# A graph layer on one core: nodes laid out in pairs, and two of four chunks of a product done in whole fp32

**Profiler page.** The page is one execution under the profiler, slowest core; times in us unless marked ns, Lnnn a source line. Parts: engine busy times, 40 slices in busy tenths (PEclk is TensorE's granted clock), DMA queues, the critical chain, the costliest instruction groups (busy, mean ns, idle before and its releaser), DMA issues.

```text
span 246.8 us, 4859 instructions
## 1 busy us (share of the span) xinstructions
PE 214.6 (87%) x934; PEld 160.8 (65%) x934; DVE 207.2 (84%) x428; ACT 165.8 (67%) x463; POOL 181.0 (73%) x192
## 2 busy tenths in 40 slices
PE   0398099799999999999999999999999999999930
PEld 0154068468686878787787778787878687877820
DVE  0226268899999999999999999999999999999761
ACT  2227262978869696859694969687885969593601
POOL 3001388797969899969898898989996989796110
PEclk9999869999999999999999999999999999999995
DMA  6999999998999998999999998999899999701011
GB/s 136 191 214 200 195 206 193 201 166 190 186 223 187 213 207 180 195 223 198 169 216 201 222 192 197 201 217 206 184 186 229 189 202 195 130 0 43 3 44 42
DMA packets 63015, 43.01 MB, mean 174 GB/s; under 512 B 4192, under 2 KB 54752, under 8 KB 63008
## 3 DMA queue, kind: packets, MB, share of 16 engines
q1 hardware_dynamic: 62880, 42.68, 93.5%
q0 software_dynamic: 128, 0.26, 0.5%
HBM read 38.73 MB, written 4.19 MB: 174 GB/s over the span
## 4 chain that ended last, share of the span: by engine, by line
PE 38%; SPq 20%; DMA 12%; issue 11%; DVE 8%; ACT 7%; POOLq 0%; DVEq 0%; ACTq 0%
SPq L202 17%; DMA xs<-in_x_dram 8%; PE rel_ps L657 6%; DMA blocks<-in_adj_dram 5%; PE rel_ps L658 4%; PE rel_ps L659 4%; PE y_ps L657 3%; DVE best L422 3%; PE y_ps L659 3%; PE y_ps L658 3%; PE z_ps L658 3%; PE z_ps L659 3%; PE z_ps L657 3%; PE rel_ps L741 2%; ACT a_hi L257 2%
## 5 line engine op out<-in xcount | busy, mean ns | idle before, releaser
L550 POOL TENSOR_TENSOR a_lo<-a,a_hi 128x512 fp32r<-128x512 f32 x60 | 76.3, 1293 | 1.6 <-ACT a_hi L257 1.6
L375 DVE STREAM_TRANSPOSE at<-blocks 128x512 f32<-128x512 f32 x64 | 44.0, 692 | 14.3 <-DMA blocks<-in_adj_dram 14.3
L267 ACT ACTIVATE at_hi<-at 128x512 fp32r<-128x512 f32 x64 | 40.9, 640 | 2.9 <-DVE at L375 2.9
L257 ACT ACTIVATE a_hi<-a 128x512 fp32r<-128x512 f32 x64 | 39.5, 617 | 4.8 <-DMA a<-in_adj_dram 4.8
L557 POOL TENSOR_TENSOR at_lo<-at,at_hi 128x512 fp32r<-128x512 f32 x30 | 38.2, 1295 | 1.4 <-ACT at_hi L267 1.4
L564 POOL TENSOR_TENSOR x_lo<-xs,x_hi 128x512 fp32r<-128x512 f32 x15 | 21.2, 1415 | 21.3 <-ACT x_hi L277 21.3
L277 ACT ACTIVATE x_hi<-xs 128x512 fp32r<-128x512 f32 x15 | 9.5, 632 | 39.8 <-DMA xs<-in_x_dram 39.8
L425 DVE TENSOR_TENSOR best<-rel_ps,best 128x512 f32<-128x512 f32 x48 | 32.9, 685 | 2.8 <-PE rel_ps L741 1.6
L285 ACT ACTIVATE o<-t,shift,rstd 128x128 f32<-128x128 f32 x62 | 25.7, 483 | 12.9 <-DVE shift L468 12.6
L594 POOL TENSOR_TENSOR rstd<-var_eps,neg_half 128x4 f32<-128x4 f32 x16 | 16.3, 1021 | 14.1 <-DVE var_eps L462 14.1
L657 PE MATMUL y_ps<-at_hi,x_hi 128*128 128x512 f32 x60 | 26.3, 438 | 0.0
(11 more groups left out here) (74 smaller groups left out, 510.2 us busy)
## 6 DMA issues: line engine op xcount, KB each, us to landing
a<-in_adj_dram SPq DMA_DIRECT2D x64, 256.0 KB, 4.8
blocks<-in_adj_dram SPq DMA_DIRECT2D x64, 256.0 KB, 8.3
xs<-in_x_dram SPq DMA_DIRECT2D x64, 64.0 KB, 6.1
out_dram<-o SPq DMA_DIRECT2D x64, 64.0 KB, 2.7
w<-in_w_dram SPq DMA_DIRECT2D x1, 448.0 KB, 10.8
bias<-in_b_dram SPq DMA_DIRECT2D x4, 64.0 KB, 5.8
tables<-in_tables_dram POOLq DMA_DIRECT2D x1, 194.5 KB, 4.0
w_edge<-in_w_dram POOLq DMA_DIRECT2D x1, 56.0 KB, 5.4
```

The lines of the kernel that those rows point to most:

```text
L257: act.activation(a_hi[odd][:, j, :], a[odd][:, j, :], ACT.Copy, accum_out=sums[odd][:, j:j + 1]).then_inc(a_hi_done, 1)
L267: act.activation(at_hi[odd][:, k, :], at[odd][:, k, :], ACT.Copy, accum_out=sums[odd][:, C + k:C + k + 1]).then_inc(at_hi_done, 1)
L375: dve.transpose(at[odd][:, k, :], blocks[odd][:, :, k * Q:(k + 1) * Q]).then_inc(at_tr, 1)
L550: pool.tensor_tensor(a_lo[odd][:, j, :], a[odd][:, j, :], a_hi[odd][:, j, :].bitcast(F32), ALU.subtract).then_inc(a_lo_done, 1)
```

**Timings so far.**

| | before |
|---|---|
| device time, median of 3 (range) | 248.16 us (247.84 to 248.35) |
| span of the profiled execution | 246.8 us |
| TensorE matmul busy (PE) | 214.6 us (87%) |
| VectorE busy (DVE) | 207.2 us (84%) |
| ScalarE busy (ACT) | 165.8 us (67%) |
| GpSimd busy (POOL) | 181.0 us (73%) |
| share of the 16 transfer engines taken by the main queue | 93.5% |
| moved | 43.01 MB, mean 174 GB/s |

**Task.**

```python
def layer(x, A1, A2, W, W_edges, b):          # A1 = A2 = adj, 512 x 512 per graph
    shifted = jnp.roll(eye, 1, axis=0)              # eye: (16, 512, 512); the roll goes over graphs
    A = jnp.stack([A1, A2, shifted, A1.T, A2.T, shifted.T, eye])         # .T within each graph
    HW = jnp.einsum('bnf,rfo->rbno', x, W[:, :F]) + jnp.einsum('rd,rdo->ro', W_edges, W[:, F:])[:, None, None, :]
    AHW = jnp.einsum('rbnm,rbmo->rbno', A, HW)
    return jnp.max(AHW, axis=0) + b
out = layernorm(x + layer(x, adj, adj, W, W_edges, b))   # over the last axis, eps 1e-5
```

**Change tried.** Node numbers are split as (h, k, e) with e = 2 and k = 4: a chunk k holds the pairs of nodes 8h + 2k + e, and lies over all 128 partitions in the order (h, e). Before, a chunk held four runs of 32 nodes, one run in each quarter of the partitions. The loads of x, of `a` and of the bias and the stores now go by chunk, each over all partitions, where they went by quarter of the partitions. The loads of the blocks stay as they were. The copies that go between node order and chunk order on ScalarE and VectorE, and the VectorE transposes, now read or write pairs of elements. In y, chunks 0 and 1 are multiplied as whole float32 tiles, one `matmul` call each in place of three, and the two VectorE subtractions that made their `_lo` parts are gone; ScalarE still writes their `_hi` parts, and sums their rows as it does so. The diff, cut to its core:

```diff
-ON_VECTOR, ON_GPSIMD = (0, 1), (2, 3)
+WHOLE, ON_GPSIMD = (0, 1), (2, 3)
...
-    x_d = x.rearrange("g (q k c) f -> g q c k f", q=4, c=Q)
-    adj_d = adj.rearrange("g (q k c) m -> g q c k m", q=4, c=Q)
-    out_d = out.rearrange("g (q k c) f -> g q c k f", q=4, c=Q)
-    bias_d = b.rearrange("(q k c) o -> q c k o", q=4, c=Q)
+    x_d = x.rearrange("g (h k e) f -> g k h e f", k=C, e=2)
+    adj_d = adj.rearrange("g (h k e) m -> g k h e m", k=C, e=2)
+    out_d = out.rearrange("g (h k e) f -> g k h e f", k=C, e=2)
+    bias_d = b.rearrange("(h k e) o -> k h e o", k=C, e=2)
     blocks_d = adj.rearrange("g (i r) (q m) -> g q r i m", r=Q, q=4)
...
+        def in_chunks(tile):
+            return tile[:].rearrange("p (h k e) -> p k h e", k=C, e=2)
+        def chunks_of(tile):
+            return tile[:].rearrange("p (k h e) -> p k h e", k=C, e=2)
...
-            def four(dst, src, s):
+            def by_quadrant(dst, src, s):
                 for q in range(4):
                     sp.dma_start(dst[q * Q:(q + 1) * Q], src[q]).then_inc(s, 16)
+            def by_chunk(dst, src, s):
+                for k in range(C):
+                    sp.dma_start(dst[:, k, :], src[k]).then_inc(s, 16)
...
-                four(a[odd], adj_d[graph], a_in[odd])
+                by_chunk(a[odd], adj_d[graph], a_in[odd])
...
-                four(xs[odd], x_d[graph], x_in[odd])
+                by_chunk(xs[odd], x_d[graph], x_in[odd])
...
-                for q in range(4):
-                    sp.dma_start(out_d[graph][q], o[odd][q * Q:(q + 1) * Q]).then_inc(stored[odd], 16)
+                for k in range(C):
+                    sp.dma_start(out_d[graph][k], o[odd][:, k, :]).then_inc(stored[odd], 16)
...
-                act.activation(xt_hi[odd][:], xt_ps[:], ACT.Copy).then_inc(xt_hi_done, 1)
+                act.activation(in_chunks(xt_hi[odd]), chunks_of(xt_ps), ACT.Copy).then_inc(xt_hi_done, 1)
...
-                    act.activation(sum_rows[:].rearrange("p (q k c) -> p k q c", q=4, k=C)[:, k],
-                                   misc_ps[:, 0:P].rearrange("p (q c) -> p q c", q=4), ACT.Copy,
+                    act.activation(in_chunks(sum_rows)[:, k], misc_ps[:, 0:P].rearrange("p (h e) -> p h e", e=2), ACT.Copy,
...
-                    after(dve, at_lo_v, len(ON_VECTOR) * (g - 2))
...
-                dve.transpose(at[odd][:, k, :], blocks[odd][:, :, k * Q:(k + 1) * Q]).then_inc(at_tr, 1)
-
-            def split_at(half, odd, k):
-                g = 2 * half + odd
-                dve.wait_ge(at_hi_done, C * g + k + 1)
-                after(dve, y_mm, g - 1)
-                dve.tensor_tensor(at_lo[odd][:, k, :], at[odd][:, k, :], at_hi[odd][:, k, :].bitcast(F32),
-                                  ALU.subtract).then_inc(at_lo_v, 1)
+                dve.transpose(at[odd][:, k, :], blocks[odd][:].rearrange("p i (h k e) -> p k i h e", k=C, e=2)[:, k]
+                              ).then_inc(at_tr, 1)
...
-                dve.tensor_tensor(xt_lo[odd][:], xt_ps[:], xt_hi[odd][:].bitcast(F32),
+                dve.tensor_tensor(in_chunks(xt_lo[odd]), chunks_of(xt_ps), in_chunks(xt_hi[odd]).bitcast(F32),
...
-                    nodes = "p (q k c) -> p q k c"
-                    op = dve.tensor_tensor(best_by_chunk[:].rearrange("p (k q c) -> p q k c", k=C, q=4),
-                                           ps.rearrange(nodes, q=4, k=C), best[:].rearrange(nodes, q=4, k=C),
+                    nodes = "p (h k e) -> p h k e"
+                    op = dve.tensor_tensor(best_by_chunk[:].rearrange("p (k h e) -> p h k e", k=C, e=2),
+                                           ps.rearrange(nodes, k=C, e=2), best[:].rearrange(nodes, k=C, e=2),
...
-                    for k in ON_VECTOR:
-                        split_at(*nxt, k)
...
-                    op = pe.transpose(xt_ps[:].rearrange("p (q k c) -> p k q c", q=4, k=C)[:, k], xs[odd][:, k, :],
-                                      ident)
+                    op = pe.transpose(xt_ps[:, k * P:(k + 1) * P], xs[odd][:, k, :], ident)
...
+                    elif k in WHOLE:
+                        pe.wait_ge(at_tr, C * g + k + 1)
+                        op = pe.matmul(y_ps[:], xs[odd][:, k, :], at[odd][:, k, :], start=first, stop=last)
                     else:
-                        if k in ON_VECTOR:
-                            pe.wait_ge(at_lo_v, len(ON_VECTOR) * (g - 1) + ON_VECTOR.index(k) + 1)
-                        else:
-                            pe.wait_ge(at_lo_g, len(ON_GPSIMD) * (g - 1) + ON_GPSIMD.index(k) + 1)
+                        pe.wait_ge(at_lo_g, len(ON_GPSIMD) * (g - 1) + ON_GPSIMD.index(k) + 1)
                         op = product(y_ps[:], (x_hi[odd][:, k, :], x_lo[odd][:, k, :]),
                                      (at_hi[odd][:, k, :], at_lo[odd][:, k, :]), first, last)
```

More of the change, by code:

```diff
@@ L145, in graph_layer @@
         at_hi_done = sem("at_hi_done")
-        at_lo_v = sem("at_lo_v")
         at_lo_g = sem("at_lo_g")
@@ L209, in load @@
                     sp.wait_ge(z_mm, 1)
-                four(a[odd], adj_d[graph], a_in[odd])
+                by_chunk(a[odd], adj_d[graph], a_in[odd])
                 after(sp, at_tr, C * (graph - 1))
-                four(blocks[odd], blocks_d[graph], blocks_in[odd])
+                by_quadrant(blocks[odd], blocks_d[graph], blocks_in[odd])
                 after(sp, x_lo_done, graph - 2)
@@ L216, in load @@
                 after(sp, y_mm, graph - 1)
-                four(xs[odd], x_d[graph], x_in[odd])
+                by_chunk(xs[odd], x_d[graph], x_in[odd])
             def store(odd, graph):
                 after(sp, o_done, C * (graph + 1))
-                for q in range(4):
-                    sp.dma_start(out_d[graph][q], o[odd][q * Q:(q + 1) * Q]).then_inc(stored[odd], 16)
-            four(xs[0], x_d[0], x_in[0])
-            four(a[0], adj_d[0], a_in[0])
-            four(blocks[0], blocks_d[0], blocks_in[0])
+                for k in range(C):
+                    sp.dma_start(out_d[graph][k], o[odd][:, k, :]).then_inc(stored[odd], 16)
+            by_chunk(xs[0], x_d[0], x_in[0])
+            by_chunk(a[0], adj_d[0], a_in[0])
+            by_quadrant(blocks[0], blocks_d[0], blocks_in[0])
             sp.dma_start(w[:], W[:, 0:FEAT, :].rearrange("r f o -> f r o")).then_inc(w_in, 16)
             load(1, 1)
-            four(bias, bias_d, bias_in)
+            by_chunk(bias, bias_d, bias_in)
             load(0, 2, after_first=True)
@@ L243, in _ @@
                     sp.wait_ge(done, before + n + 1)
-                    sp.dma_start(out_d[GRAPHS - 1][:, :, j], o[1][:, j, :]).then_inc(stored[1], 16)
+                    sp.dma_start(out_d[GRAPHS - 1][j], o[1][:, j, :]).then_inc(stored[1], 16)
             for s in stored:
@@ L524, in step @@
                 take_max(g, 6)
-                if early:
-                    for k in ON_VECTOR:
-                        split_at(*nxt, k)
             graphs(dve, step)
@@ L618, in step @@
                     if not late:
-                        pool.wait_ge(bias_in, 4 * 16)
+                        pool.wait_ge(bias_in, 64)
                         add_bias(half, odd)
```

**Estimate beforehand.** TensorE was taken to set the steady pace, 12.87 us a graph ending near 12.95, with the head bound by transfers. Sum: 248.2 + 1.3 for the steady part - 3 for the head = 246.5 us, between 241.5 and 252.

**Outcome.** Change in run time: +3.1%.

The kernel went from 248.0 us to 255.92 us (medians of 4 runs each; the fourth run of the kernel before took 247.10 us), a ratio of 1.0311 with a 95% interval of 1.0273 to 1.0349: 7.9 us slower. The span of the profiled execution went from 246.8 to 253.9 us.

A forecast was written before the change was run, and what follows sets the result against it.

The forecast's parts named there:

- TensorE as the one engine that sets the pace: Steady part: TensorE sets 12.87 us a graph, 49 split steps of 0.23 us plus nine transposes at 1.1 us.
- What fp32 chunks add to TensorE: y product on TensorE: a whole chunk 0.88 us against 0.69; two add 0.38 us a graph, 5.7 us over 15.
- what VectorE gives back: VectorE: two 812 ns subtractions a graph removed, 1.6 us, ending nearly all waits for the maximum, 0.3 us a graph.
- 0.4 us of stalls: TensorE, per graph: some 0.4 us of stalls remain, mostly its wait for VectorE's running maximum, 11.7 us in 23 times.
- The gain in the head: Transfer-bound head: a and x loads, over 40% of some 7 MB, write all partitions at once; 3 us gained.
- Pairs at the same cost: Strided reads of pairs were taken to cost the same as before.
- The way to a slower end: Whole kernel: transfers gain nothing, half the stalls stay, fp32 chunks cost 15 x 0.25 us, 252 us; slower by over 0.2%: 0.35.

**Why the prediction was wrong.**

**The step that failed: the time in which SyncE issues the new transfers stood at nothing.** The prediction, 246.5 us where 255.92 was measured, took TensorE as the one engine that sets the pace. It added up what the change costs and gives back there, 1 to 1.5 us worse in all, and gave the transfers an effect in the head only. In the steady part it so left out a second loop, which was already as long as TensorE's: a round of two graphs. In it ScalarE normalizes a graph, SyncE issues its store, then the loads of `a`, of the blocks and of x, x lands, ScalarE rounds it, and about 10 us later in its fixed order has normalized the graph two further on. Before the change it was 16.0 us from the store's issue to the rounding of x and 10.2 us back, 26.2 us for two graphs. The change made it 28.3 us.

Taking TensorE as the pace setter was half right. TensorE's period of 12.87 us, from 117.63 to 130.50, was read off a single pair of instructions; the next one is 13.29 us (start us, duration us, what, in the chain of the kernel before):

```profile
143.79 0.75 DVE best L422
```

Together the two periods are 26.16 us, as long as the round. In the kernel before the chain that ended last follows the round from 46 to 90 us and TensorE with the running maximum from 91 to 155 us, and TensorE has 38% of it in all; after the change it has 5%. ScalarE's idle time waiting for x, 39.8 us before the change and the longest wait of that profile, pointed to the round. Such a wait does not prove that a loop binds, though: with the store behind the loads it was still 37.8 us, in a kernel that took 246.06 us.

**The main cause, with its number.** One issue of the new transfers on SyncE's queue takes 0.54 to 0.61 us where the old ones took 0.32 to 0.34. Four for the store and four for `a` stand ahead of x in the round and add 1.0 us each. The part from the store's issue to the rounding of x went from 16.0 to 18.3 us, the rest of the round stayed near 10, and over the eleven graphs of the steady part the kernel lost 11.0 us. That the time to issue is enough to do this is shown by doubling the number of those issues in the kernel before, each for half the data: its round became 28.2 us, and the kernel took 260.57 us, 4.55% over before. That run added more issuing than the change did, about 4 us against 2.0, and won some of it back in x, so it shows the cause and not its exact size. The size is read from the trace: of the 2.1 us by which the round grew, 1.95 lie between the issue of the store and the first issue of x. And with the whole change kept but the store issued behind the next loads of `a` and the blocks, so that these loads do not stand behind the wait for the normalization, the kernel took 246.06 us. Neither the pairs nor the transfers over all partitions cost that time wherever they stand.

**What fp32 chunks add to TensorE, and what VectorE gives back.** For the two whole fp32 chunks 0.38 us a graph was predicted and 0.28 measured: mechanism right, size near. The two dropped subtractions on VectorE were to end nearly all of TensorE's waits for the maximum, 0.3 us a graph, so that both together made the kernel 1 to 1.5 us slower. Alone, in the old layout, the two made it 1.55 us faster, 247.24 us against 248.79; how much of that each of the two accounts for was not separated. The prediction's rows did not fit together here: it had 0.4 us of stalls left for a graph, but the wait that it named as most of them, 11.7 us in all, is over 0.7 us a graph. With the chunks alone that wait fell to 5.5 us. After the whole change it was 8.9, most likely because ScalarE and VectorE themselves start later behind the late x and blocks (argued from their longer waits, not tried).

**The gain in the head: right, its size partly by luck.** 3 us were estimated without a row, and the first store came 3.8 us sooner. With the new layout alone it came 3.0 us sooner, with the fp32 chunks alone 0.6. A load of 256 KB of `a` lands in 3.7 us (median; 4.8 before). The Trainium skill's page "DMA: Bandwidth & Descriptors" asks, under "Rules for kernel authors", for 128 partitions and at least 1 MiB per transfer to reach the most bandwidth. These loads meet the first of the two only; the trace agrees as far as that goes. In the steady part a better rate could help in places only: while x landed the share of the transfer engines reached 1.19, but ahead of `a` a window of 1 us shows 9 GB/s.

**Pairs at the same cost: nearly right.** VectorE's transposes went from 692 to 703 ns, ScalarE's rounding of the transposed x from 623 to 705 ns, 0.1 us a graph.

**The way to a slower end** that was named, transfers that gain nothing and half of the stalls left at 252 us, was not what happened. The transfers gained; their issuing lost.

**What to carry to other kernels.**

Beside summing what the busiest engine has to do, close the loop: follow one buffer from its load to the store that lets the next load be issued, and look whether each part begins as the one before it ends. That the parts add up to the period proves nothing, since they always do; it is the lack of slack that counts. Two loops can be equally long, as here, and then a change must be priced in both, with the time to issue a transfer as one of the terms. An in-order queue that holds a store, which waits for the end of a long chain, ahead of loads whose buffers are already free passes this wait on to the loads: put the loads first. The Trainium skill's page "DMA: Bandwidth & Descriptors" advises, under "Rules for kernel authors", to issue a transfer early and to wait for it late, so that its fixed setup cost overlaps with work. The runs agree that early loads pay, though what they hid here was the wait of a store ahead of them: the changed kernel went from 1.031 to 0.984 of the time of the kernel before.

**What the runs showed of the hardware.**

- The length of an issue on SyncE's queue does not follow bytes or rows: 0.32 us for 64 rows and 0.32 to 0.34 us for 128 rows on 32 partitions, 0.35 us for 512 rows on 32 partitions (the blocks), 0.54 to 0.61 us for 128 rows on 128 partitions, 0.62 us for 256 rows on every second partition. Whether it is the number of partitions or the number of dimensions of the pattern was not separated. The form of a transfer is not all: single issues of x took up to 3.4 us in the kernel before, and the unchanged blocks took 0.58 us each behind the transfers over every second partition.
- The share of the transfer engines says little of the pace: with transfers over all partitions their main queue took 80.2% in place of 93.5% for the same bytes in the kernel that needs 255.92 us, and 79.9% in the one that needs 246.06 us.
- A whole fp32 multiplication of 128x128 by 128x512 shows as two instructions of 593 ns; two such chunks and the two split ones took 0.28 us longer than four split ones.
